# Regrouping GpSimd's sums of softmax weights: four by four for 16 chunks, two by two for 8, with two denominator rounds a step

### What does this kernel compute?

```python
def _L2_attn_ref(x, w_qkv, w_out, b_out, w1, wv, w2, ln1_g, ln1_b, ln2_g, ln2_b):
    H = 8
    HD = 32
    B, N, D = x.shape                       # 2, 3136, 64
    scale = HD ** (-0.5)
    q, k, v = jnp.split(x @ w_qkv.T, 3, axis=-1)
    q, k, v = (to_heads(q), to_heads(k), to_heads(v))
    sim = jnp.einsum('bhid,bhjd->bhij', q, k) * scale
    attn = jax.nn.softmax(sim, axis=-1)
    o = jnp.einsum('bhij,bhjd->bhid', attn, v)
...
t = t + _L2_attn_ref(_ln_t(t), ...)
t = t + _L2_ffn_ref(_ln_t(t), ...)
t = t + _L3_attn_ref(_ln_t(t), ...)
t = t + _L3_ffn_ref(_ln_t(t), ...)
```

### What was edited?

In each step GpSimd sums chunks 0 to 15 four by four, as running sums in place (three additions for a group, of which the second and third read the sum that the one before wrote), and chunks 16 to 23 two by two as before. That makes 16 additions and 8 finished sums a step, not 12 and 12. TensorE then runs two denominator rounds of four products a step, at slot 23 of the step and seven slots into the next, not three. The waits are counted anew; each tile of `sums` now has a fixed place in the step.

```diff
--- before.py
+++ after.py
@@ -1160,8 +1160,14 @@
     PACE = 8
     SUMS = 8
     O_RING = 2
-    ROUNDS, PAIRS = NCH // SIDES, NCH // 2
-    DENS = PAIRS // SIDES
+    ROUNDS = NCH // SIDES
+
+    LONG = SIDES * SIDES
+    ADDS, DENS = 3 * SIDES + SIDES, 2
+
+    def added(c):
+
+        return 3 * (c // 4) + max(c % 4, 1) if c < LONG else 3 * SIDES + (c - LONG) // 2 + 1
     M_BUFS, GB = (3, 1) if APART else (2, 2)
     PIECE = hd * NQ // P
     DP = 112
@@ -1240,7 +1246,7 @@
 
     value_rounds = [at(SIDES * r + SIDES - 1 + LAG if APART else 2 * SIDES * (r // 2 + 1) + LAG)
                     for r in range(ROUNDS - 1)] + [at(END)]
-    den_rounds = [at(2 * SIDES * (r + 1) - 1 + 2 * LAG) for r in range(DENS - 1)] if APART else []
+    den_rounds = [at(LONG + 2 * SIDES - 1)] if APART else []
     step_ends, copies = at(END), at(END)
     den_ends, stores = (at(DEN_END), at(DEN_END + 1)) if APART else ({}, at(END + 1))
     LAST_END = DEN_END if APART else END
@@ -1312,15 +1318,21 @@
             if not APART:
                 return
             for g in range(STEPS):
-                for i in range(PAIRS):
-                    k, n = PAIRS * g + i, NCH * g + 2 * i
-                    pool.wait_ge(exp_done, n + 2)
-                    if k >= SUMS:
-
-                        before, r = divmod(k - SUMS, PAIRS)
-                        pool.wait_ge(den_summed, (DENS + 1) * before + r // SIDES + 1)
-                    pool.tensor_tensor(sums[:, k % SUMS, :], prob[:, n % PROBS, :], prob[:, (n + 1) % PROBS, :],
-                                       ALU.add).then_inc(paired, 1)
+                for c in range(LONG + 2 * SIDES):
+                    n, into = NCH * g + c, sums[:, c // 4 if c < LONG else SIDES + (c - LONG) // 2, :]
+                    first = c % (4 if c < LONG else 2)
+                    if first == 0:
+                        continue
+                    pool.wait_ge(exp_done, n + 1)
+                    if first == 1:
+                        if g >= 1:
+
+                            pool.wait_ge(den_summed, (DENS + 1) * (g - 1) + (1 if c < LONG else 2))
+                        one = prob[:, (n - 1) % PROBS, :]
+                    else:
+                        pool.wait_ge(paired, ADDS * g + added(c) - 1)
+                        one = into
+                    pool.tensor_tensor(into, one, prob[:, n % PROBS, :], ALU.add).then_inc(paired, 1)
 
         @block.sync
         def _(sp):
@@ -1447,12 +1459,12 @@
 
             def sum_weights(g, r):
 
-                pe.wait_ge(paired, PAIRS * g + SIDES * (r + 1))
+                pe.wait_ge(paired, ADDS * g + (3 * SIDES if r == 0 else ADDS))
                 if r == 0 and g >= 1:
 
                     pe.wait_ge(d_copied, g)
                 for i in range(SIDES):
-                    mm = pe.matmul(psD[COL * i:COL * (i + 1), 0:TB], ones[:], sums[:, (PAIRS * g + SIDES * r + i) % SUMS, :],
+                    mm = pe.matmul(psD[COL * i:COL * (i + 1), 0:TB], ones[:], sums[:, SIDES * r + i, :],
                                    start=(r == 0), stop=False, skip_group_check=True)
                 mm.then_inc(den_summed, 1)
 
@@ -1516,7 +1528,7 @@
                         if APART:
                             g, c = divmod(n - PROBS, NCH)
                             if c < NCH - 1:
-                                act.wait_ge(paired, PAIRS * g + c // 2 + 1)
+                                act.wait_ge(paired, ADDS * g + added(c))
                             else:
                                 act.wait_ge(den_summed, (DENS + 1) * (g + 1))
                     act.activation(prob[:, n % PROBS, :], psS[:, n % RING, 0:TB], ACT.Exp, scale=scale).then_inc(exp_done, 1)
```

### Where does the old version spend its time?

The page is one execution under the profiler, slowest core; times in us unless marked ns, Lnnn a source line. Parts: engine busy times, 40 slices in busy tenths (PEclk is TensorE's granted clock), DMA queues, the critical chain, the costliest instruction groups (busy, mean ns, idle before and its releaser), DMA issues. The chain is left out here.

```text
span 2459.2 us, 46576 instructions; the slowest of 8 cores (2441.7 to 2459.2 us)
## 1 busy us (share of the span) xinstructions
PE 2137.1 (87%) x16081; PEld 1334.6 (54%) x16081; DVE 1620.0 (66%) x4046; ACT 1371.6 (56%) x3073; POOL 889.8 (36%) x810
## 2 busy tenths in 40 slices
PE   4599999637999999999999999999486996799993
PEld 2477777335555555555555555555145554455542
DVE  4588888364777777777777777776134662678742
ACT  4288888312566666666666666666222452366661
POOL 1111211001566767666666666676202002100000
PEclk9799999756899999999999999999775896699995
DMA  5222222022111212021121202110303000121101
GB/s 156 64 45 44 50 43 47 8 45 58 22 39 53 52 40 66 13 69 36 53 52 40 66 16 79 26 53 13 102 6 68 1 1 16 19 31 30 26 20 27
DMA packets 100800, 104.22 MB, mean 42 GB/s; under 512 B 71140, under 2 KB 89286, under 8 KB 97302
## 3 DMA queue, kind: packets, MB, share of 16 engines
q1 hardware_dynamic: 100566, 101.24, 18.3%
HBM read 44.34 MB, written 26.63 MB: 29 GB/s over the span
## 5 line engine op out<-in xcount | busy, mean ns | idle before, releaser
L1549 DVE TENSOR_REDUCE a_part_max<-a_psM 128x1 f32<-128x448 f32 (+1 forms) x1600 | 985.0, 673 | 335.8 <-PE a_psM L1415 333.9
L1522 ACT ACTIVATE a_prob<-a_psS 128x448 f32<-128x448 f32 (+1 forms) x1800 | 820.7, 542 | 391.8 <-PE a_psS L1429 386.5
L1322 POOL TENSOR_TENSOR a_sums<-a_prob 128x448 f32<-128x448 f32 x672 | 769.5, 1164 | 369.1 <-ACT a_prob L1522 368.8
L1429 PE MATMUL a_psS<-a_QS,a_KS 97*128 97x448 f32 (+1 forms) x1800 | 675.6, 392 | 8.7 <-DMA a_QS<-a_neg 3.2
L1415 PE MATMUL a_psM<-a_KS,a_QS 96*128 96x448 f32 (+1 forms) x1792 | 658.1, 389 | 23.4 <-PEq L95 12.1
L1429 PEld LDWEIGHTS a_psS<-a_QS,a_KS 97*128 97x128 f32 x1800 | 339.2, 190 | 267.8 <-issue 130.9
L1444 PE MATMUL a_psO<-a_prob,a_V 128*32 128x448 f32 (+1 forms) x3456 | 397.5, 542 | 0.0
L1415 PEld LDWEIGHTS a_psM<-a_KS,a_QS 96*128 96x128 f32 (+1 forms) x1792 | 336.3, 192 | 107.3 <-DVE a_part_max L1549 61.8
L512 ACT ACTIVATE na_S<-na_S,na_low 112x280 f32<-112x280 f32 x448 | 223.6, 524 | 60.1 <-DVE na_low L544 57.6
L446 PE MATMUL na_psT<-ident,na_S 112*100 112x112 f32 (+1 forms) x1344 | 202.1, 262 | 16.2 <-ACT na_probT L500 13.0
L435 PE MATMUL na_psS<-na_KS,na_QS 128*112 128x280 f32 x448 | 170.3, 382 | 21.7 <-DMA na_KS<-scratch_na_qk 21.5
(11 more groups left out here) (287 smaller groups left out, 1779.2 us busy)
## 6 DMA issues: line engine op xcount, KB each, us to landing
scratch_a_part<-a_O SPq DMA_DIRECT2D x56, 224.0 KB
a_sides<-scratch_a_part SPq DMA_DIRECT2D x8, 1568.0 KB, 8.3
scratch_na_qk<-np_parts SPq DMA_DIRECT2D x14, 448.0 KB, 2.6
na_QS<-scratch_na_qk SPq DMA_DIRECT2D x64, 98.0 KB
na_KS<-scratch_na_qk SPq DMA_DIRECT2D x64, 98.0 KB
a_KS<-a_k_hi SPq DMA_DIRECT2D x16, 392.0 KB
a_QS<-a_q_hi SPq DMA_DIRECT2D x16, 392.0 KB
scratch_a_den<-a_D SPq DMA_DIRECT2D x224, 1.8 KB
```

Of the source, the lines that this page charges most:

```text
L1322: pool.tensor_tensor(sums[:, k % SUMS, :], prob[:, n % PROBS, :], prob[:, (n + 1) % PROBS, :], ALU.add).then_inc(paired, 1)
L1429: pe.matmul(psS[:, n % RING, 0:TB], KS[u % qk.bufs][r, P * c:P * (c + 1)], QS[u % qk.bufs][r, TB * s:TB * (s + 1)], start=True, stop=True) ...
L1522: act.activation(prob[:, n % PROBS, :], psS[:, n % RING, 0:TB], ACT.Exp, scale=scale).then_inc(exp_done, 1)
L1549: dve.tensor_reduce(part_max[0:QC, seg[0] % 2, at:at + len(pairs)], psM[0:QC, bank:bank + len(pairs), 0:KB], AX.X, ALU.max).then_inc(item_ ...
```

### What were the times without the change?

| what | value |
|---|---|
| times of three runs | 2463.49, 2616.47, 2633.2 us |
| their median | 2616.47 us |
| the profiled execution's own time | 2460.99 us |
| its span, slowest core | 2459.2 us |
| spans of the 8 cores | 2441.7 to 2459.2 us |
| TensorE (PE) busy over the span | 2137.1 us, 87% |
| VectorE (DVE) | 1620.0 us, 66% |
| ScalarE (ACT) | 1371.6 us, 56% |
| GpSimd (POOL) | 889.8 us, 36% |

### Faster or slower?

New time over old: 0.9954, so close to no change.

The changed kernel took 2448.5 to 2450.5 us, against 2463.3 and 2463.5 us before, which is 13 to 15 us less. (The runs above 2500 us, of either kernel, had the cores of a die at a lower clock and are not compared.) The ratio is 0.9954, with a 95% interval from 0.9934 to 0.9974: by it the kernel is faster by some 11 us (6 to 16 us), where 37 us were forecast, from 2461 to 2424 us.

What follows compares the result with a forecast made beforehand. TensorE's order of work was taken to set the length of the 56 steps. From 2461 us, 41 us for the dropped rounds left 2420, a little more for GpSimd stalls: 2424 us, range 2408 to 2466.

Steps and rivals of the forecast that it cites:

- A dropped denominator round: On TensorE, one denominator round fewer in each step: worth 0.74 us, 41 us over the 56 steps.
- GpSimd would need 19.1 us a step: On GpSimd, each step: 16 additions at 1.145 us, 18.3 us, with waits for its own result come to 19.1 us.
- the wait for GpSimd's own result: On GpSimd, eight of 16 additions a step wait for the sum just before them, by estimate 0.1 us each.
- 19.1 us of GpSimd work, just under TensorE's 19.2: In each of the 56 steps, GpSimd's 19.1 us stay under TensorE's 19.9 - 0.7 = 19.2 us.
- 4 us (2420 to 2424): Over the whole kernel: a little more than 2420 us if GpSimd stalls TensorE here and there; predicted 2424 us.
- The lag that the buffers allow: Within a step, GpSimd falls behind in the first 16 chunks, then catches up; 16 weights and late rounds allow some 5 us.
- its way to the other side: GpSimd's own-result wait is 0.3 us or more: 20.7 us a step, 45 us more, 2506 us; over 2% slower, chance 0.10.

### Why was the prediction wrong?

**What held.** A dropped denominator round was priced at 0.74 us, 41 us for 56 of them. With the round dropped and GpSimd's 12 additions a step kept, a plain step fell from 19.53 to 18.77 us, the stretch of the 56 steps by 39.8 us, and the kernel to 0.9857 of its time. That GpSimd would need 19.1 us a step also came out, with 19.15 us measured, but by luck: an addition was taken at 1.145 us, its duration in the profile, where the next independent one starts after 1.11 us (0.56 us a step too much), and the wait for GpSimd's own result at 0.1 us, where 0.18 us were measured (0.64 us too little). The 0.1 us was a guess that rested on no row.

By the Trainium skill, page "GPSIMD Engine Reference", section "Elementwise — side-by-side cycle accounting", an addition of two inputs takes about 2.6 cycles an element. As an estimate at the 1.2 GHz of that page's section "Specifications", 448 elements come to 0.97 us, and this trace is not far: the shortest addition took 1.127 us, 0.16 us more than the elements alone.

**The step that failed: "19.1 us of GpSimd work, just under TensorE's 19.2".** GpSimd's figure was right and TensorE's was mis-sized. TensorE's 19.2 us were the stretch divided by 56, less 0.7. The mean of 19.9 us holds the two slow steps at each head's end and the steps with projections of 23 to 24.6 us; the other steps took 19.53 us and would have taken 18.77. GpSimd's 19.15 us are above that, so in the plain steps GpSimd set the pace, and TensorE waited for it at the denominator rounds, 46 us in all on core 0. The forecast had left 4 us (2420 to 2424) for such waits. The lag that the buffers allow does not help against a rate: behind a head's end the first two plain steps still took 18.8 and 19.0 us, then the lag was used up and the steps took 19.13 us.

**The main cause of the measured outcome** is GpSimd's four added additions a step. They took back 25.7 us of the 39.8 us: the changed kernel's stretch was 1103.1 us, and with its two rounds but 12 additions it was 1077.3 us. Step by step, nearly all of it lies in three places (sums over the steps of each kind, medians of the cores):

- 9.4 us at the heads' ends, 293.0 against 283.6 us for fourteen steps;
- 8.7 us in the other steps, 749.4 against 740.7 us, where GpSimd's 19.15 us stand over TensorE's 18.77;
- 6.6 us in the last two steps, 36.5 against 29.9 us. There are no more maxima to look ahead for, so TensorE's last step takes 12.8 us with 12 additions, and with GpSimd's 16 it took 18.

**GpSimd's pace** was shown by a kernel with the same 16 additions and the same finished sums, put in another order: each four as two pairs and a merge, with an addition of another group between a sum and the one that reads it, so that none of the 16 waited for the one just before it. The plain steps were then 18.77 us again, the ratio 0.9918, and 13 of the 25.7 us came back. The prediction had this mechanism as its way to the other side, with a wait of 0.3 us or more and a slower kernel. By its own sum (16 x 1.145 = 18.3 us against 19.2 us) a wait of 0.11 us already used up the margin, so a part of the gain could be lost long before the kernel got slower; that middle case is what happened.

**The heads' ends were not in the prediction.** There VectorE sums tiles in SBUF, and each such addition that met a running addition of GpSimd waited for its end. With the third round put back, so that TensorE set the pace at 19.53 us, 16 additions made the stretch 15.7 us longer than 12: 2.9 us in the last steps and the rest, but for a few tenths, at the heads' ends: a denominator sum of VectorE took 0.71 us for 0.42, the first sum of sides 1.76 for 1.02, the maxima behind them came late, and TensorE stood. In the changed kernel one such wait of TensorE for the maxima is 2.03 us long; at the same place before it was 0.87 us. Cutting VectorE's additions there to a single column, in both kernels, left the difference as it was (15.3 us), because one column also had to wait: 30 of 42 such operations began during a GpSimd addition, and each ended within 0.03 us of it. Replacing them with operations that read one tile brought the first step of a head's end to 20.0 us with 12 and with 16 additions, and left 0.5 of 1.8 us a head. So it is the waiting of VectorE's two-tile operations for GpSimd that costs most there, not their length and not the additions by themselves.

Both tiles have to lie in SBUF. In the steps with projections VectorE subtracts an SBUF tile from one in PSUM (`psM`). On core 0 of the changed kernel seven of the eight subtractions below began while a GpSimd addition ran, one of them with 1.0 us of it still ahead, and all eight took the same time (tile view, min/median/max ns):

```profile
L1554 DVE TENSOR_TENSOR a_q_lo<-a_psM,a_q_hi x8: 565/566/567, 1042.0 to 1065.3; 128x392 fp32r<-128x392 f32 x8
```

The timelines show the place of the 2.03 and the 0.87 us. Before, core 6 (DVE, and PEld's row of the wait):

```profile
1213.35 1.35 DVE L1565 TENSOR_TENSOR a_den<-a_den 112x28 f32<-112x28 f32 x3
...
1215.60 0.19 PEld L1415 LDWEIGHTS a_psM<-a_KS,a_QS 96*128 96x128 f32 x1 [0.87 <-DVE a_part_max L1549]
```

The changed kernel, core 0, with one of GpSimd's rows behind (POOL):

```profile
1201.54 2.51 DVE L1577 TENSOR_TENSOR a_den<-a_den 112x28 f32<-112x28 f32 x3
1204.08 0.33 DVE L1579 RECIPROCAL a_den<-a_den 112x28 f32<-112x28 f32 x1
1204.33 1.09 DVE L1561 TENSOR_REDUCE a_part_max<-a_psM 128x1 f32<-128x448 f32 x2
...
1204.94 0.19 PEld L1427 LDWEIGHTS a_psM<-a_KS,a_QS 96*128 96x128 f32 x1 [2.03 <-DVE a_part_max L1561]
1205.33 1.87 DVE L1590 TENSOR_TENSOR a_whole<-a_sides 128x784 f32<-128x784 f32 x1
...
1209.25 1.07 DVE L1590 TENSOR_TENSOR a_whole<-a_whole,a_sides 128x784 f32<-128x784 f32 x1
...
1209.45 1.88 POOL L1335 TENSOR_TENSOR a_sums<-a_prob 128x448 f32<-128x448 f32 x1
```

The three sums of denominators took 2.51 us, where before they took 1.35 us. The wait goes both ways: GpSimd's addition at 1209.45, which began during VectorE's sum of sides, took 1.88 us, where most take 1.14 to 1.15.

The Trainium skill, page "SBUF — State Buffer", section "SBUF: two separate sides", says that VectorE and GpSimd share one pair of ports under an exclusive lock, which a VectorE operation with two SBUF inputs also needs against a GpSimd operation that reads SBUF, and that whoever comes second is blocked until the first one's instruction has ended. The runs agree: operations of one column with two SBUF tiles took 0.15 us beside an idle GpSimd and otherwise lasted to the end of the running addition, and operations with one SBUF tile took 0.33, 0.57 and 0.96 us whatever GpSimd did.

**What stays open.** Half a microsecond a head in the second step of a head's end, with one-tile operations. And how much of the 9.4 us of the changed kernel at the heads' ends is VectorE's waiting and how much GpSimd's own lag was not separated by a run. The trace points to VectorE: over these fourteen steps, core 1, the idle time of TensorE and its weight load that ended with a maximum was 43.1 us, against 32.7 us with 12 additions, and that which ended with a sum of GpSimd 6.7 against 1.7 us. The kernel in which no addition waits for the one before it, where GpSimd has slack in the plain steps, lost 8.5 us there.

### What carries over to other kernels?

When a change moves work from the engine that sets the pace to another, compare both in the plain, repeating step, not in the mean of the stretch: the mean is raised by the slow places, and exactly there the receiving engine cannot use the time. Here the receiving engine missed the new pace by 0.4 us a step (19.15 for 18.77), and 0.18 us for each of eight additions that read the sum just written was enough for that; putting an independent addition between them gave back 13 us. Small prices that nobody has measured, such as that wait, are best set against the margin that they have to fit in. An engine filled to 94% (188 of 200 us) also meets its neighbour more often, so list what else runs on VectorE with two SBUF inputs before filling GpSimd, and look at the last step of a loop, where other work has run out.

### What did the runs show of the hardware?

- A VectorE operation on two SBUF tiles of one column took 0.15 us while GpSimd was idle. The division at a head's end, cut to one column, took 1.07 us in the mean beside 16 additions a step. Its busy time in the profile is then mostly a wait, and shrinking the operation does not help.
- The same kind of operation with one tile in PSUM and one in SBUF took 0.57 us for 392 columns, also when it began during a GpSimd addition.
- A GpSimd addition that began during a VectorE operation on two SBUF tiles took 1.88 us, for 1.15 us otherwise.
- A GpSimd addition of 128x448 in FP32 starts 1.11 us after an independent one, and 1.29 us after one whose result it reads.
- A VectorE reciprocal of 784 columns took 5.04 us, a reduction over the same columns 0.96 us.
